# Ln and Exp of one activation table set for roots and sigmoids, and pooled sums made in four quarters of the partitions

## The chip, the cores and the metric

One core of one Trainium2 chip runs the whole program in one launch. The metric is the device time of that launch in microseconds, taken as the median of several runs. The profile and the trace come from one further execution by the hardware profiler.

## What is computed

The reference takes 16 images of 64 channels by 64x64 pixels and gives 64 tokens of 64 channels for each. Cut to what matters here:

```python
# tokens: every 8x8 window of pixels is pooled by an attention of 8 heads whose query is the window's mean
q = x.reshape(b, d, gw, GS, gh, GS).mean(axis=(3, 5))
attn = softmax(scores);  ctx = einsum('bhqk,bhkd->bhqd', attn, vp);  h = q + ctx @ Wo.T + bo
# attention over the 64 tokens, between layer norms: (x - mean) * rsqrt(var + eps)
h = h + layernorm(attn(layernorm(layernorm(h))))
# product-key memory: top 16 of 64 twice, top 16 of the sums, rows gathered from two tables of 32768 rows
k = einsum('bnhk,bnhkd->bnhd', kv_scores, keys_table[ind]);  v = the same of values_table
h = h + causal_attention(q, k, v) @ Wo
# differential attention: a norm by head, and gates
out = (out - mu) * rsqrt(var + eps) * ln_gamma + ln_beta
h = h + ((out * (1 - LAMBDA_INIT)) * sigmoid(x @ Wg + bg)) @ Wout + bout
# feed-forward on the better half of the tokens; gelu in its tanh form is z * sigmoid(2 * 0.798 * (z + 0.0447 z^3))
h = h + scatter(gelu(sel @ w1 + b1) @ w2 * weight)
```

## The kernel before

Two images are one pair, whose 128 tokens lie on the 128 partitions; there are eight pairs. Everything is fp32 but for some masks. The work of a pair is cut into `front` (pooling, first attention, the key scores), `search` (the top-k searches and the list of row numbers), `gather` (128 indirect DMAs for a pair, each of which fetches one row of the tables for every partition), `rows` (the gathered rows, weighted and summed by TensorE, in eight chunks of 16 DMAs), and `back` (memory attention, differential attention, feed-forward, output).

Each engine runs its own program of these parts. The order is written by hand: every part is a Python generator, `in_turns` takes one step of each in turn, and semaphores tie the engines together. The prologue runs `front(0)` alone, then `search(0)` in two halves. `gather` on GpSimd (POOL, L442 to L464) waits for the row numbers (`s_idx`, set after L1134 on VectorE) and, from the second pair on, for the chunk's place in `gath` to be free (`s_gu`). A loop then runs `front(i + 2)`, `search(i + 1)`, `back(i - 1)` and `rows(i)` interleaved, while POOL gathers. After the loop `back(pairs - 2)` runs with `rows(pairs - 1)`, and last `back(pairs - 1)` runs alone, after the last gather.

In `front`, the pooled sums (L515 to L523) are 32 products for each pair: the turned x tile of a window pair, 128x128, is loaded as weights, and 32 columns of `probT_a` stream through it. Each fp32 product is two instructions of TensorE in the trace. The result is 128x32 with channels on the partitions. ScalarE copies it to `y_a` (L806), and L527 multiplies it by the value weights. SyncE reloads `xw` and `xT` for the next pair once `s_ya` says that L520 is done (L437).

A layer norm (`normalize`, L976) takes mean and variance on VectorE, Sqrt of the variance on ScalarE (`deviation`, L810, and L901, L933, L939), and then on VectorE a reciprocal (L983, L1260) and a scaling (L984, L1261). The gates' sigmoid is Exp on ScalarE (L916), then an addition and a reciprocal on VectorE (L1257, L1258); gelu has the same three steps (L947, L1289, L1290).

Sqrt and Exp lie in different activation tables, so ScalarE has table loads between them, put in automatically; where a part runs alone (`alone=True`), a dummy activation on `table_seed` (`preload`, L780) draws them ahead.

Of the kernel before, what the change touches and what calls it, by code (L numbers as in the profile page):

```python
# [21 lines left out]
ALU = mybir.AluOpType  # L22
ACT = mybir.ActivationFunctionType
AX = mybir.AxisListType

P = 128
# [3 lines left out]
GW = 8  # L30
# [5 lines left out]
D3 = 32  # L36
HID = 256
KEEP = N // 2 - 1
EPS = 1e-5
NEG = -1e30  # L40
LOWEST = -3.0e38
# [9 lines left out]
GELU_C = 2.0 * 0.7978845608028654  # L51
# [57 lines left out]
def vit_tower_kernel(nc, a, out):  # L109
    pairs = a["xw"].shape[0] // P  # L110
    with ExitStack() as ctx:
        def sb(name, shape, dt=F32):
            return ctx.enter_context(nc.sbuf_tensor(name, shape, dt))

        def sem(name):
            return ctx.enter_context(nc.semaphore(name))
# [9 lines left out]
        ident, ident2, m8, m16 = part("ident"), part("ident2"), part("m8"), part("m16")  # L126
# [40 lines left out]
        probT_a = sb("probT_a", [P, 1024])  # L167
        y_a = prob_a
        z_a = q_exp
        ctx_a = sb("ctx_a", [P, N])  # L170
# [78 lines left out]
        table_seed = sb("table_seed", [P, 1])  # L249
        s3 = sp2[:, :].rearrange("p (h x) -> p h x", x=P)  # L250
# [49 lines left out]
        s_ya = sem("pool_sums")  # L300
        s_yac = sem("pool_sums_copied")
        s_za = sem("pool_values")
        s_ctx = sem("pool_context")
        s_tok = sem("tokens")
        s_varf = sem("front_variances")
        s_stdf = sem("front_deviations")
        s_hh = sem("attn_input")
# [55 lines left out]
        s_wo = sem("memory_projected")  # L363
        s_varb = sem("back_variances")
        s_stdb = sem("back_deviations")
        s_xb = sem("back_input")
# [5 lines left out]
        s_g3e = sem("diff_gates_in")  # L372
        s_g3x = sem("diff_gates_exps")
        s_s3 = sem("diff_scores")
# [11 lines left out]
        s_ge = sem("gelu_arguments")  # L386
        s_gx = sem("gelu_exps")
        s_gl = sem("gelu_done")
# [92 lines left out]
        def _(eng):  # L481
            def front(p):
# [33 lines left out]
                for gw in range(GW):  # L516
                    eng.wait_ge(s_ptac, 2 * p + gw // 4 + 1)
                    for q in range(4):
                        u = (gw * 4 + q) * 32
                        ins = eng.matmul(FB[2 + u // 512][:, u % 512:u % 512 + 32], xT[:, gw, q * P:(q + 1) * P],  # L520
                                         probT_a[:, u:u + 32], start=True, stop=True)
                    if gw % 4 == 3:
                        ins.then_inc(s_ya, 1)  # L523
                yield
                for n in range(2):
                    eng.wait_ge(s_yac, 2 * p + n + 1)
                    eng.matmul(FB[n][:, :], wvT[:, :], y_a[:, n * 512:(n + 1) * 512], start=True, stop=True)\  # L527
                       .then_inc(s_za, 1)
# [247 lines left out]
        def _(eng):  # L776
            def copy(o, i, s, scale=1.0):
                eng.activation(o, i, ACT.Copy, scale=scale).then_inc(s, 1)  # L778

            def preload(func):  # L780

                eng.activation(table_seed[:, :], eps[:, :], func)

            def front(p, alone=False):
                yield
# [15 lines left out]
                if alone:  # L801
                    preload(ACT.Sqrt)
# [12 lines left out]
                yield  # L815
                deviation(2)
                if alone:
                    preload(ACT.Exp)
                yield
# [11 lines left out]
                copy(o1T[:, :], FB[3][0:C, 0:P], s_o1c)  # L831
                if alone:
                    preload(ACT.Sqrt)
                yield
                deviation(3)
                yield
                deviation(4)
                if alone:
                    preload(ACT.Exp)
                yield  # L840
# [33 lines left out]

            def back(p, alone=False):
                eng.wait_ge(s_qb, p + 1)
# [19 lines left out]
                copy(o2T[:, :], BB[0][:, :], s_o2c)  # L896
                if alone:
                    preload(ACT.Sqrt)
                yield
                eng.wait_ge(s_varb, 3 * p + 1)  # L900
                eng.activation(std_b[:, 0:1], mv_b[:, 1:2], ACT.Sqrt, bias=eps[:, :]).then_inc(s_stdb, 1)  # L901
# [3 lines left out]
                if alone:  # L905
                    preload(ACT.Exp)
                yield
# [19 lines left out]
                for n in range(2):  # L927
                    copy(a3T[:, n * 512:(n + 1) * 512], BB[1 + n][:, :], s_a3tc)
                if alone:
                    preload(ACT.Sqrt)  # L930
                yield
                eng.wait_ge(s_varb, 3 * p + 2)
                eng.activation(std_b[:, :], mean3[:, :], ACT.Sqrt, bias=eps[:, :], scale=1.0 / D3).then_inc(s_stdb, 1)  # L933
                yield
# [3 lines left out]
                eng.wait_ge(s_varb, 3 * p + 3)  # L938
                eng.activation(std_b[:, 0:1], mv_b[:, 1:2], ACT.Sqrt, bias=eps[:, :]).then_inc(s_stdb, 1)  # L939
# [3 lines left out]
                if alone:  # L943
                    preload(ACT.Exp)
                yield
                eng.wait_ge(s_ge, p + 1)
                eng.activation(z1b[:, :], z1b[:, :], ACT.Exp, scale=-GELU_C).then_inc(s_gx, 1)  # L947
                yield
# [8 lines left out]
            eng.wait_ge(s_cf, 16)  # L957
            preload(ACT.Exp)
            in_turns(front(0, alone=True))
            in_turns(search(0, 0))  # L960
# [9 lines left out]
            in_turns(back(pairs - 2), rows(pairs - 1))  # L970
            in_turns(back(pairs - 1, alone=True))
            eng.wait_ge(s_st, 16 * (pairs + 1))

        @block.vector
        def _(eng):
            def normalize(step, p, k, n, o, i, stats, mv, std, s_var, s_std):  # L976

                step(eng.bn_stats(stats[:, :], i), apart=True)
                eng.bn_aggr(mv[:, :], stats[:, :]).then_inc(s_var, 1)
                yield  # L980
                eng.wait_ge(s_var, n * p + k)
                eng.wait_ge(s_std, n * p + k)
                step(eng.reciprocal(std[:, 0:1], std[:, 0:1]))  # L983
                return eng.tensor_scalar(o, i, mv[:, 0:1], std[:, 0:1], ALU.subtract, ALU.mult)  # L984

            def front(p):
# [40 lines left out]
                for n in range(2):  # L1027
                    eng.wait_ge(s_za, 2 * p + n + 1)
                    ins = eng.tensor_tensor(z_a[:, n * 512:(n + 1) * 512].rearrange("p (g r) -> p g r", r=16),  # L1029
                                            FB[n][:, :].rearrange("p (g r) -> p g r", r=16),  # L1030
                                            bc(m8[:, :], [32], [1]), ALU.mult)
# [164 lines left out]
            def back(p):  # L1196
# [166 lines left out]
SETUP_STEPS = 4  # L1363
FRONT_STEPS = 29
SEARCH_STEPS = 33
FIRST_STEPS = 24
BACK_STEPS = 39

# [97 lines left out]
```

## Time and profile before

| | us |
|---|---|
| median of 3 runs | 1495.5 |
| lowest and highest run | 1491.22, 1496.24 |
| the profiled execution, its own time | 1495.97 |
| span of the profiled execution | 1494.2 |

| engine | busy, us | share of the span |
|---|---|---|
| GpSimd (POOL) | 1001.9 | 67% |
| VectorE (DVE) | 728.5 | 49% |
| TensorE (PE) | 726.9 | 49% |
| ScalarE (ACT) | 353.0 | 24% |

Busy time is an average over stages; which engine sets the end of a stage is read from the timeline and from the waits. All times in the rows are counted from the start of the span. In a row of the timeline the bracket at the end gives how long the engine had been idle and what ended that; no bracket means that it had been busy or idle for a very short time. The ends of TensorE's matmuls are modelled, so two neighbours may overlap a little.

### The profile page before, as it was taken

To read this page: it belongs to the slowest core of one execution; us is meant where nothing else is said; L and a number is where in the kernel's file an instruction comes from. 1 tells how busy PE (TensorE), PEld (TensorE's weight loads), DVE (VectorE), ACT (ScalarE), POOL (GpSimd) and SP (SyncE) were. 2 spreads that over 40 slices of the span, in tenths; PEclk is the share of its full clock that TensorE was granted. 3 is DMA by queue.
4 is the path that set the end of the run, shared out by engine and by line. 5 is a ranking of instruction groups with operands and counts; after the bars stand their busy time and mean duration, and the time that the engine had idled before them with its cause. 6 is when DMAs were issued, how large, how long until landed. Compare 5 with 4: busy or idle time off the path is not lost. (4 is left out here: it accounts for less than half of the span.)

```text
span 1494.2 us, 16407 instructions
## 1 busy us (share of the span) xinstructions
PE 726.9 (49%) x4952; PEld 527.2 (35%) x4952; DVE 728.5 (49%) x2969; ACT 353.0 (24%) x998; POOL 1001.9 (67%) x1037
## 2 busy tenths in 40 slices
PE   4512731866657753576256651675236212622253
PEld 3401520646345542364235431544123102421132
DVE  3276266268569664565357554656236500222015
ACT  2200210223433330234013420343024100400032
POOL 0017777777777777777777777777777777777710
PEclk9555555556665655556556555666555555555555
DMA  5201411231411411141113211111111111111100
GB/s 208 113 6 51 166 52 49 87 129 51 163 51 51 162 51 55 51 161 52 54 50 118 96 52 52 51 49 53 53 52 51 51 54 51 53 53 53 53 9 1
DMA packets 37884, 105.33 MB, mean 70 GB/s; under 512 B 17968, under 2 KB 17968, under 8 KB 34480
## 3 DMA queue, kind: packets, MB, share of 16 engines
q0 software_dynamic: 32768, 67.17, 15.6%
q1 hardware_dynamic: 3456, 33.56, 5.6%
q10 hardware_dynamic: 1584, 3.82, 0.7%
q14 instruction: 57, 0.47, 0.1%
q8 instruction: 19, 0.31, 0.1%
HBM read 104.22 MB, written 0.26 MB: 70 GB/s over the span
## 5 line engine op out<-in xcount | busy, mean ns | idle before, releaser
L462 POOL DMA_INDIRECT gath<-in_table,idx_live x1024 | 999.1, 976 | 317.2 <-issue 307.2
L608 PE MATMUL sums<-gath,w_live 128*32 128x128 f32 x2048 | 129.6, 402 | 404.5 <-DMA gath<-in_table,idx_live 404.5
L608 PEld LDWEIGHTS sums<-gath,w_live 128*32 128x32 f32 x2048 | 73.4, 153 | 451.7 <-DMA gath<-in_table,idx_live 416.2
L1207 DVE TENSOR_REDUCE max<-back 128x4 f32<-128x512 f32 x16 | 10.9, 690 | 209.4 <-PE back L651 209.0
L520 PE MATMUL front<-probT_a,xT 128*128 128x32 f32 x512 | 94.8, 363 | 0.0
L520 PEld LDWEIGHTS front<-probT_a,xT 128*128 128x128 f32 x512 | 94.3, 290 | 0.9 <-issue 0.9
L454 POOL COPY idx_live<-idx_stage 128x64 uint32<-128x64 uint32 x2 | 0.5, 240 | 104.8 <-DVE idx_stage L1134 104.8
L778 ACT ACTIVATE k_exp<-back 64x512 f32<-64x512 f32 x16 | 8.6, 584 | 238.6 <-PE back L639 238.6
L920 ACT ACTIVATE sp<-back,max 128x128 f32<-128x128 f32 x128 | 44.9, 391 | 24.9 <-DVE max L1230 24.8
L660 PE MATMUL back<-packed,sp 128*128 128x128 f32 x64 | 16.3, 430 | 59.6 <-DVE sp L1213 59.6
L995 DVE TENSOR_REDUCE qsum<-xw 128x32 f32<-128x2048 f32 x16 | 35.9, 2280 | 16.9 <-issue 13.8
L591 PE MATMUL front<-packed,fidx 64*64 64x64 f32 x64 | 5.8, 323 | 76.7 <-DVE fexp L1124 76.7
L1029 DVE TENSOR_TENSOR q_exp<-front,packed 128x512 f32<-128x512 f32 x16 | 11.1, 692 | 64.8 <-PE front L527 64.8
L705 PE MATMUL back<-k_exp,q3T 128*128 128x512 f32 x64 | 41.1, 729 | 0.0
L1118 DVE TENSOR_REDUCE fidx<-sims 128x16 f32<-128x800 f32 (+1 forms) x42 | 39.1, 930 | 1.4
L1115 DVE TENSOR_TENSOR sims<-pos,packed 128x800 f32<-128x800 f32 (+1 forms) x42 | 39.0, 929 | 0.9
L1004 DVE TENSOR_SCALAR qp<-front,packed 128x64 f32<-128x64 f32 x8 | 2.3, 284 | 73.7 <-PE front L486 73.7
L1230 DVE TENSOR_REDUCE max<-back 128x4 f32<-128x512 f32 x32 | 22.1, 692 | 32.4 <-PE back L705 32.4
L778 ACT ACTIVATE prob_a<-sums 128x512 f32<-128x512 f32 x16 | 9.5, 591 | 109.7 <-PE sums L608 109.7
L651 PE MATMUL back<-kv,k_exp 64*128 64x128 f32 x128 | 35.0, 428 | 0.0
L778 ACT ACTIVATE sp<-back 128x512 f32<-128x512 f32 x32 | 18.2, 596 | 70.0 <-PE back L660 38.4
L660 PEld LDWEIGHTS back<-packed,sp 128*128 128x128 f32 x64 | 11.7, 218 | 62.9 <-DVE sp L1213 62.3
(277 smaller groups left out, 1816.5 us busy)
## 6 DMA issues: line engine op xcount, KB each, us to landing
xw<-in_xw SPq DMA_DIRECT2D x16, 1024.0 KB, 6.6
xT<-in_xT SPq DMA_DIRECT2D x8, 2048.0 KB, 14.3
gath<-in_table,idx_live POOLq DMA_INDIRECT x1024
packed<-in_packed ACTq DMA_DIRECT2D x1, 1665.5 KB, 19.9
packed<-in_packed ACTq DMA_DIRECT2D x1, 1320.5 KB, 11.5
packed<-in_packed ACTq DMA_DIRECT2D x1, 490.0 KB, 6.3
out_h<-out_sb ACTq DMA_DIRECT2D x8, 32.0 KB
```

The costliest lines, as they stand in the source:

```text
L462: eng.indirect_dma_start(gath[:, t, :], None, a["table"], bass.IndirectOffsetOnAxis(idx_live[:, side, t:t + 1], axis=0))\
L520: ins = eng.matmul(FB[2 + u // 512][:, u % 512:u % 512 + 32], xT[:, gw, q * P:(q + 1) * P], probT_a[:, u:u + 32], start=True, stop=True)
L608: ins = eng.matmul(sums[g:g + 32, c % 4 * P:(c % 4 + 1) * P], w_live[:, lo:lo + 32], gath[:, t, :], start=(t % 4 == 0), stop=(t % 4 == 3))
L651: ins = eng.matmul(BB[1 + n][:, h % 4 * P:(h % 4 + 1) * P], qc[:, h * P:(h + 1) * P], kv[0:C, :, h], start=False, stop=(h % 4 == 3))
L660: ins = eng.transpose(BB[1 + h // 4][:, h % 4 * P:(h % 4 + 1) * P], s2[:, h * P:(h + 1) * P], ident[:, :])
L705: eng.matmul(BB[n % 3][:, :], q3T[:, m * P:(m + 1) * P], k_exp[:, m, half * 4:half * 4 + 4, :], start=False, stop=True).then_inc(s_s3, 1)
L778: eng.activation(o, i, ACT.Copy, scale=scale).then_inc(s, 1)
L920: ins = eng.activation(s3[:, h, :], BB[h // 4 % 3][:, h % 4 * P:(h % 4 + 1) * P], ACT.Exp, bias=max3[:, h:h + 1], accum_out=sum3[:, h:h + 1])
L995: ins = eng.tensor_reduce(qsum[:, n * 32:(n + 1) * 32], xw[:, n * 2048:(n + 1) * 2048].rearrange("p (w x) -> p w x", w=32), AX.X, ALU.add)
L1115: step(eng.tensor_tensor(o, bc(pos[:, h:h + n, j:j + 8], [nc_], [3]), bc(places_of[:, :], [n, 8], [1, 2]), ALU.is_equal))
L1118: step(eng.tensor_reduce(fidx[:, :].rearrange("p (h j) -> p h j", h=NH)[:, h:h + n, j:j + 8], o, AX.X, ALU.add))
L1230: eng.tensor_reduce(max3[:, 4 * n:4 * n + 4], BB[n % 3][:, :].rearrange("p (h x) -> p h x", h=4), AX.X, ALU.max, negate=True).then_inc(s_m ...
```

## The change

It has two parts. First, the pooled sums swap their operands: 32 columns of `probT_a` are the weights and the 128 columns of the x tile stream, and the four products of a window group go to four quarters of the partitions (32 rows each). The result has its rows and columns exchanged, so it is copied (`yT_a`, which lies on `qk`), turned by eight TensorE transposes, and copied again to `y_a`. Second, a root's reciprocal is Exp(-0.5 Ln(var + eps)) and a sigmoid is Exp(-Ln(1 + Exp(-x))), all on ScalarE; VectorE's reciprocals and additions for them go, and so do the dummy activations. One table set that holds Ln, Exp and Copy is loaded by hand at the start, which drops all automatic loads.

```diff
 # TensorE, front
-                        ins = eng.matmul(FB[2 + u // 512][:, u % 512:u % 512 + 32], xT[:, gw, q * P:(q + 1) * P],
-                                         probT_a[:, u:u + 32], start=True, stop=True)
+                        ins = eng.matmul(FB[2 + gw // 4][32 * q:32 * q + 32, gw % 4 * P:(gw % 4 + 1) * P],
+                                         probT_a[:, u:u + 32], xT[:, gw, q * P:(q + 1) * P], start=True, stop=True)
                     if gw % 4 == 3:
                         ins.then_inc(s_ya, 1)
                 yield
+                for gw in range(GW):
+                    if gw % 4 == 0:
+                        eng.wait_ge(s_yac, 2 * p + gw // 4 + 1)
+                        eng.nop(nofuse=True)
+                    ins = eng.transpose(FB[gw // 4][:, gw % 4 * P:(gw % 4 + 1) * P], yT_a[:, gw * P:(gw + 1) * P],
+                                        ident[:, :])
+                    if gw % 4 == 3:
+                        ins.then_inc(s_yt, 1)
                 for n in range(2):
-                    eng.wait_ge(s_yac, 2 * p + n + 1)
-                    eng.matmul(FB[n][:, :], wvT[:, :], y_a[:, n * 512:(n + 1) * 512], start=True, stop=True)\
+                    eng.wait_ge(s_ytc, 2 * p + n + 1)
+                    eng.matmul(FB[2 + n][:, :], wvT[:, :], y_a[:, n * 512:(n + 1) * 512], start=True, stop=True)\
                        .then_inc(s_za, 1)
 # ScalarE, front
                 for n in range(2):
                     eng.wait_ge(s_ya, 2 * p + n + 1)
-                    copy(y_a[:, n * 512:(n + 1) * 512], FB[2 + n][:, :], s_yac)
-                yield
+                    copy(yT_a[:, n * 512:(n + 1) * 512], FB[2 + n][:, :], s_yac)
+                yield
+                for n in range(2):
+                    eng.wait_ge(s_yt, 2 * p + n + 1)
+                    copy(y_a[:, n * 512:(n + 1) * 512], FB[n][:, :], s_ytc)
                 yield
                 def deviation(k):
                     eng.wait_ge(s_varf, 4 * p + k)
-                    eng.activation(std_f[:, :], mv_f[:, 1:2], ACT.Sqrt, bias=eps[:, :]).then_inc(s_stdf, 1)
+                    eng.activation(std_f[:, :], mv_f[:, 1:2], ACT.Ln, bias=eps[:, :]).then_inc(s_lnf, 1)
+                    eng.wait_ge(s_lnf, 4 * p + k)
+                    eng.activation(std_f[:, :], std_f[:, :], ACT.Exp, scale=-0.5).then_inc(s_stdf, 1)
...
 # ScalarE, back: the gates; gelu the same on z1b, and three roots like deviation
                 eng.wait_ge(s_g3e, p + 1)
+                eng.activation(g3[:, :], g3[:, :], ACT.Exp, scale=-1.0).then_inc(s_g3l, 1)
+                eng.wait_ge(s_g3l, 2 * p + 1)
+                eng.activation(g3[:, :], g3[:, :], ACT.Ln, bias=1.0).then_inc(s_g3l, 1)
+                eng.wait_ge(s_g3l, 2 * p + 2)
                 eng.activation(g3[:, :], g3[:, :], ACT.Exp, scale=-1.0).then_inc(s_g3x, 1)
...
 # ScalarE, start
                 eng.wait_ge(s_cf, 16)
-            preload(ACT.Exp)
-            in_turns(front(0, alone=True))
+
+            eng.add_instruction(mybir.InstLoadActFuncSet(name=nc.get_next_instruction_name(),
+                                                         act_func_set_id=LN_EXP_COPY, ins=[], outs=[]))
+            in_turns(front(0))
...
 # VectorE
-                step(eng.reciprocal(std[:, 0:1], std[:, 0:1]))
...
                 eng.wait_ge(s_g3x, p + 1)
-                step(eng.tensor_scalar(g3[:, :], g3[:, :], 1.0, None, ALU.add))
-                step(eng.reciprocal(g3[:, :], g3[:, :]))
                 eng.wait_ge(s_stdb, 3 * p + 2)
-                step(eng.reciprocal(std_b[:, :], std_b[:, :]))
...
                 eng.wait_ge(s_gx, p + 1)
-                step(eng.tensor_scalar(z1b[:, :], z1b[:, :], 1.0, None, ALU.add))
-                step(eng.reciprocal(z1b[:, :], z1b[:, :]))
```

## Rows read from the trace of the kernel before

**Rows 1.** Page, groups of instructions: busy us, mean ns | idle before, releaser.

```profile
L462 POOL DMA_INDIRECT gath<-in_table,idx_live x1024 | 999.1, 976 | 317.2 <-issue 307.2
```

**Rows 2.** Timeline of POOL, first and last of the gathers: start us, us, instruction.

```profile
105.30 0.23 POOL L454 COPY idx_live<-idx_stage 128x64 uint32<-128x64 uint32 x1 [104.84 <-DVE idx_stage L1134]
...
1423.32 0.94 POOL L462 DMA_INDIRECT gath<-in_table,idx_live  x1 [0.30 <-issue]
```

**Rows 3.** Timeline of VectorE and of POOL, row numbers of pair 1.

```profile
255.41 0.29 DVE L1134 CAST idx_stage<-front 128x128 uint32<-128x128 f32 x1 [10.37 <-PE front L591]
...
271.65 0.29 POOL L447 COPY idx_live<-idx_stage 128x128 uint32<-128x128 uint32 x1
```

**Rows 4.** Windows of the gathers alone, pairs 1, 6, 7: stretch, us, busy (count), clock, DMA.

```profile
272.00:438.10 166.10, 126.51 (x128) 0.61 0.30 102
...
1099.00:1263.00 164.00, 124.34 (x128) 0.52 0.18 52
1264.00:1425.00 161.00, 121.48 (x128) 0.52 0.18 52
```

**Rows 5.** Timeline of TensorE, prologue, around the pooled sums.

```profile
33.34 1.12 PE L510 MATMUL front<-packed,prob_a 128*128 128x128 f32 x4 [1.00 <-DVE prob_a L1023]
34.25 13.70 PE L520 MATMUL front<-probT_a,xT 128*128 128x32 f32 x64
47.76 3.76 PE L527 MATMUL front<-prob_a,packed 128*128 128x512 f32 x4
```

**Rows 6.** Windows of L520 alone: stretch, us, PE busy, weight loads busy, granted clock.

```profile
34.00:48.00 14.00, 13.70 (x64) 13.78 (x64) 0.50 0.00 0
```

**Rows 7.** Windows of L503 alone, front of pair 2, columns as in rows 6.

```profile
270.00:276.00 6.00, 3.87 (x64) 2.77 (x64) 0.54 0.18 51
```

**Rows 8.** Timeline of TensorE, second half of L503 in a later front.

```profile
470.24 1.08 PE L503 MATMUL front<-xw,qk 128*32 128x128 f32 x32
```

**Rows 9.** Timeline of TensorE and ScalarE, tail: four transposes and the copy behind.

```profile
1427.66 1.11 PE L617 MATMUL sums<-packed,prob_a 128*128 128x128 f32 x4 [0.72 <-ACT prob_a L778]
1428.81 0.60 ACT L778 ACTIVATE kv<-sums 128x512 f32<-128x512 f32 x1 [1.21 <-PE sums L617]
```

**Rows 10.** Timeline of ScalarE and VectorE, prologue: a root, and a small Exp.

```profile
56.07 0.29 ACT L812 ACTIVATE std_f<-mv_f,packed 128x1 f32<-128x1 f32 x1 [7.49 <-DVE mv_f L979]
56.47 0.16 DVE L983 RECIPROCAL std_f<-std_f 128x1 f32<-128x1 f32 x1 [0.43 <-ACT std_f L812]
56.67 0.32 DVE L984 TENSOR_SCALAR xn_f<-h_f,mv_f,std_f 128x64 f32<-128x64 f32 x1
...
131.36 0.20 ACT L963 ACTIVATE lexp<-lsum 128x2 f32<-128x2 f32 x1 [11.47 <-DVE lsum L1335]
```

**Rows 11.** Timeline of TensorE and ScalarE, prologue, around the last dummy activation.

```profile
71.82 0.39 PE L563 MATMUL front<-packed,xn_f 128*64 128x128 f32 x1 [4.17 <-DVE xn_f L984]
...
72.48 0.25 ACT L778 ACTIVATE xcT<-front 64x128 f32<-64x128 f32 x1
```

**Rows 12.** Timeline of ScalarE, tail: the gates' Exp and the next work.

```profile
1453.10 0.48 ACT L916 ACTIVATE g<-g 128x256 f32<-128x256 f32 x1
1456.48 0.37 ACT L920 ACTIVATE sp<-back,max 128x128 f32<-128x128 f32 x1 [2.90 <-DVE max L1230]
```

**Rows 13.** Timeline of VectorE and ScalarE, tail: the norm by head and the gates.

```profile
1473.00 0.42 DVE L1255 TENSOR_TENSOR o<-o,packed 128x256 f32<-128x256 f32 x1
1473.12 0.30 ACT L933 ACTIVATE std_b<-mean,packed 128x8 f32<-128x8 f32 x1 [4.20 <-DVE mean L1252]
...
1475.80 0.42 DVE L1261 TENSOR_TENSOR o<-o,std_b 128x256 f32<-128x256 f32 x1
```

**Rows 14.** Timeline of ScalarE and VectorE, tail: gelu.

```profile
1486.29 0.42 ACT L947 ACTIVATE g<-g 128x256 f32<-128x256 f32 x1 [2.44 <-DVE g L1282]
...
1487.53 1.75 DVE L1290 RECIPROCAL g<-g 128x256 f32<-128x256 f32 x1
1489.31 0.43 DVE L1291 TENSOR_TENSOR q3T<-q3T,g 128x256 f32<-128x256 f32 x1
```

More of the change, by code:

```diff
@@ L39 @@
 EPS = 1e-5
+LN_EXP_COPY = 6
 NEG = -1e30
@@ L168, in vit_tower_kernel @@
         y_a = prob_a
+        yT_a = qk
         z_a = q_exp
@@ L248, in vit_tower_kernel @@
         sums_sb = prob_a[:, 0:512]
-        table_seed = sb("table_seed", [P, 1])
         s3 = sp2[:, :].rearrange("p (h x) -> p h x", x=P)
@@ L301, in vit_tower_kernel @@
         s_yac = sem("pool_sums_copied")
+        s_yt = sem("pool_sums_turned")
+        s_ytc = sem("pool_sums_turned_copied")
         s_za = sem("pool_values")
@@ L305, in vit_tower_kernel @@
         s_varf = sem("front_variances")
+        s_lnf = sem("front_logarithms")
         s_stdf = sem("front_deviations")
@@ L364, in vit_tower_kernel @@
         s_varb = sem("back_variances")
+        s_lnb = sem("back_logarithms")
         s_stdb = sem("back_deviations")
@@ L372, in vit_tower_kernel @@
         s_g3e = sem("diff_gates_in")
-        s_g3x = sem("diff_gates_exps")
+        s_g3l = sem("diff_gates_logarithms")
+        s_g3x = sem("diff_gates_ready")
         s_s3 = sem("diff_scores")
@@ L386, in vit_tower_kernel @@
         s_ge = sem("gelu_arguments")
-        s_gx = sem("gelu_exps")
+        s_gxl = sem("gelu_logarithms")
+        s_gx = sem("gelu_factors")
         s_gl = sem("gelu_done")
@@ L778, in copy, with front @@
                 eng.activation(o, i, ACT.Copy, scale=scale).then_inc(s, 1)
-            def preload(func):
-                eng.activation(table_seed[:, :], eps[:, :], func)
-            def front(p, alone=False):
+            def front(p):
                 yield
@@ L800, in front @@
                     copy(probT_a[:, n * 512:(n + 1) * 512], FB[n][:, :], s_ptac)
-                if alone:
-                    preload(ACT.Sqrt)
                 yield
@@ L816, in front @@
                 deviation(2)
-                if alone:
-                    preload(ACT.Exp)
                 yield
@@ L831, in front @@
                 copy(o1T[:, :], FB[3][0:C, 0:P], s_o1c)
-                if alone:
-                    preload(ACT.Sqrt)
                 yield
@@ L837, in front @@
                 deviation(4)
-                if alone:
-                    preload(ACT.Exp)
                 yield
@@ L873, in rows, with back @@
                 copy_turned(p, 0)
-            def back(p, alone=False):
+            def back(p):
                 eng.wait_ge(s_qb, p + 1)
@@ L896, in back @@
                 copy(o2T[:, :], BB[0][:, :], s_o2c)
-                if alone:
-                    preload(ACT.Sqrt)
                 yield
                 eng.wait_ge(s_varb, 3 * p + 1)
-                eng.activation(std_b[:, 0:1], mv_b[:, 1:2], ACT.Sqrt, bias=eps[:, :]).then_inc(s_stdb, 1)
+                eng.activation(std_b[:, 0:1], mv_b[:, 1:2], ACT.Ln, bias=eps[:, :]).then_inc(s_lnb, 1)
+                eng.wait_ge(s_lnb, 3 * p + 1)
+                eng.activation(std_b[:, 0:1], std_b[:, 0:1], ACT.Exp, scale=-0.5).then_inc(s_stdb, 1)
                 yield
@@ L904, in back @@
                 copy(xbT[:, :], BB[2][0:C, 0:P], s_xbtc)
-                if alone:
-                    preload(ACT.Exp)
                 yield
@@ L928, in back @@
                     copy(a3T[:, n * 512:(n + 1) * 512], BB[1 + n][:, :], s_a3tc)
-                if alone:
-                    preload(ACT.Sqrt)
                 yield
                 eng.wait_ge(s_varb, 3 * p + 2)
-                eng.activation(std_b[:, :], mean3[:, :], ACT.Sqrt, bias=eps[:, :], scale=1.0 / D3).then_inc(s_stdb, 1)
+                eng.activation(std_b[:, :], mean3[:, :], ACT.Ln, bias=eps[:, :], scale=1.0 / D3).then_inc(s_lnb, 1)
+                eng.wait_ge(s_lnb, 3 * p + 2)
+                eng.activation(std_b[:, :], std_b[:, :], ACT.Exp, scale=-0.5).then_inc(s_stdb, 1)
                 yield
@@ L938, in back @@
                 eng.wait_ge(s_varb, 3 * p + 3)
-                eng.activation(std_b[:, 0:1], mv_b[:, 1:2], ACT.Sqrt, bias=eps[:, :]).then_inc(s_stdb, 1)
+                eng.activation(std_b[:, 0:1], mv_b[:, 1:2], ACT.Ln, bias=eps[:, :]).then_inc(s_lnb, 1)
+                eng.wait_ge(s_lnb, 3 * p + 3)
+                eng.activation(std_b[:, 0:1], std_b[:, 0:1], ACT.Exp, scale=-0.5).then_inc(s_stdb, 1)
                 yield
@@ L942, in back @@
                 copy(xbT[:, :], BB[0][0:C, 0:P], s_xbtc)
-                if alone:
-                    preload(ACT.Exp)
                 yield
                 eng.wait_ge(s_ge, p + 1)
-                eng.activation(z1b[:, :], z1b[:, :], ACT.Exp, scale=-GELU_C).then_inc(s_gx, 1)
+                eng.activation(z1b[:, :], z1b[:, :], ACT.Exp, scale=-GELU_C).then_inc(s_gxl, 1)
+                eng.wait_ge(s_gxl, 2 * p + 1)
+                eng.activation(z1b[:, :], z1b[:, :], ACT.Ln, bias=1.0).then_inc(s_gxl, 1)
+                eng.wait_ge(s_gxl, 2 * p + 2)
+                eng.activation(z1b[:, :], z1b[:, :], ACT.Exp, scale=-1.0).then_inc(s_gx, 1)
                 yield
@@ L970, in _ @@
             in_turns(back(pairs - 2), rows(pairs - 1))
-            in_turns(back(pairs - 1, alone=True))
+            in_turns(back(pairs - 1))
             eng.wait_ge(s_st, 16 * (pairs + 1))
@@ L1029, in front @@
                     ins = eng.tensor_tensor(z_a[:, n * 512:(n + 1) * 512].rearrange("p (g r) -> p g r", r=16),
-                                            FB[n][:, :].rearrange("p (g r) -> p g r", r=16),
+                                            FB[2 + n][:, :].rearrange("p (g r) -> p g r", r=16),
                                             bc(m8[:, :], [32], [1]), ALU.mult)
@@ L1363 @@
 SETUP_STEPS = 4
-FRONT_STEPS = 29
+FRONT_STEPS = 25
 SEARCH_STEPS = 33
 FIRST_STEPS = 24
-BACK_STEPS = 39
+BACK_STEPS = 32
 _OUT = ((16, 64, 64), "float32")
```

1 line of the change is left out of this document (removed).

## Prediction

> **What bounds the kernel now.** I read the page's groups first. POOL's line there [rows 1] has 1024 gathers of 0.976 us with 317.2 us idle before them, of which 307.2 us is its own issue: 0.30 us before each gather. So nearly no gather waits for another engine. The timeline of POOL then shows where this stream lies [rows 2]: POOL is idle until 105.30 us, waiting for the first row numbers, and issues its last gather at 1423.32 us, which ends at 1424.26. The span (1494.2) is thus three stretches in a row: a prologue of 105.3 us, a stream of 1319.0 us that POOL paces by itself, and a tail of 1494.2 - 1424.3 = 69.9 us, in which the last pair's `back` runs alone. A microsecond saved on TensorE, VectorE or ScalarE counts once if it lies on the prologue's or the tail's path, and not at all in the stream as long as POOL is fed. So each part of the change is priced three times: in `front(0)`, in the stream, and in `back(7)`.
>
> How well POOL is fed is seen in the row numbers. The tightest pair is 1: ready at 255.41 + 0.29 = 255.7, taken at 271.65, a slack of 16 us [rows 3].
>
> **The change in the stream.** Here I take no gain and no loss. The swapped sums take TensorE time off each front; ScalarE's table loads inside the loop go as well. Against that, TensorE now waits in one turn for two copies of ScalarE instead of one (`s_yac` before the transposes, `s_ytc` before L527). Behind these waits are queued the `rows` and `back` steps of that turn. Each costs some microseconds of lateness at most, with the 16 us of slack in front of POOL. VectorE's wait for the roots moves from a reciprocal to the scaling and has the same releaser. Were the cover gone, each microsecond of lateness beyond it would move the end by one.
>
> The other thing that could change in the stream is the length of a gather. Among pairs 0 to 6 the 128 gathers of pair 1 took longest, 126.51 us, and those of pair 6 least, 124.34; pair 7's took 121.48 [rows 4]. Pair 7's stretch has no `front` and no `search` beside it, but it has a whole `back` with both long reciprocals, of 1.75 us as L1290 [rows 14], and still a gather takes 0.949 us, against 0.94 of a single one [rows 2]. So what VectorE loses by the change is not what lengthens gathers; the long ones come from work that stays. Only their chance meetings are drawn anew. Pairs 0 to 6 took 999.1 - 121.5 = 877.6 us [rows 1, 4]; all seven at 126.51 would make 8 us more, all at 124.34 7 us less. Seven at one end is far from what they did, so I take 0 and put half of that, +-4 us, in the range.
>
> The Trainium skill (SBUF — State Buffer, the part on its two sides) says that VectorE in a two-port mode, or with two SBUF inputs against a GpSimd operation that reads SBUF, shares a port pair with GpSimd as an exclusive lock: who starts first has it for the whole instruction. If the removed operations were of that kind, the stream would shrink; this case's pair 7 does not bear that out for them. What it would give is a rival below.
>
> **The pooled sums in the prologue.** Now: the 64 instructions of L520 run from 34.25 to 47.95 at a granted clock of 0.50, 0.214 us each, with the weight loads busy all the while (13.78 us) [rows 5, 6]: each loads a 128x128 tile to stream 32 columns. L527 starts at 47.76.
>
> After: the form is that of L503, which stands in the same front: 32 weight columns, 128 streamed columns, four quarters. Its 64 instructions took 3.87 us at clock 0.54 [rows 7], including the turn from a full-width product into quarters and back. At the faster clock a half took 1.08 us [rows 8], so 2.16 for both. I take 3.87, as L520 ran throughout at 0.50, the lower level of 1.2 GHz. From the end of the transposes before (33.34 + 1.12 = 34.46) the sums then end at 34.46 + 3.87 = 38.33. The added path takes a bank's four transposes at 1.11, 0.04 to a copy and the copy at 0.60 [rows 9], and 0.11 from ScalarE to its follower [rows 10]. The first copy is hidden behind the second half's products. The second ends at 38.33 + 0.04 + 0.60 = 38.97, with the first bank's transposes beside it (to 39.44); the second bank's run from 39.08 to 40.19. The first bank's second copy ends at 39.44 + 0.04 + 0.60 = 40.08, so L527 starts at about 40.19. The second bank's copy ends at 40.8, ahead of L527's second half. Gain: 47.76 - 40.19 = 7.6 us; with the faster clock 1.7 more. ScalarE is free for the copies: the next work that it waits for is the variance at 56.07 [rows 10]. SyncE's loads for the next pair, released by `s_ya`, start 9.6 us earlier; no row waits for them.
>
> By the Trainium skill (TensorEngine Tiling (Array Packing), sections on speedup and key properties), 32 columns allow up to four times the rate, and a change of tiling mode drains TensorE. Estimated from that page, the sums would take 13.70 / 4 = 3.4 us plus two drains; the row's 3.87 holds the drains, and the two differ by half a microsecond.
>
> **The roots.** Now: Sqrt at 56.07 for 0.29, 0.11 to the reciprocal at 56.47, and the scaling at 56.67: 0.60 in all [rows 10]. After: Ln, for which no row exists, at Sqrt's 0.29 (same operands); 0.11 to a follower that waits, taken also for ScalarE waiting for itself; Exp without a bias tile at 0.20 as the small Exp [rows 10]; 0.11 to VectorE: 0.71, so +0.1 us for each root. Ends: +0 if ScalarE waits for itself for nothing, +0.2 if Exp costs 0.29. `front(0)` has four on its path: +0.4. Queued behind the added wait are copies whose inputs come from that root, so nothing else is delayed. The dummy activations lie in ScalarE's idle time but for the last: TensorE ends at 71.82 + 0.39 = 72.21 and the copy starts at 72.48 [rows 11], 0.2 late. That goes. The one load by hand falls at about 7 us, with the first copy due at 20.
>
> Prologue: -7.6 + 0.4 - 0.2 = **-7.4 us**, and POOL starts by that much earlier.
>
> **The tail.** Two roots on the path (L901, L939): +0.2. The gates: ScalarE's Exp runs at 1453.10 for 0.48 [rows 12]; Ln and a second Exp at the same price and 0.1 between end at 1454.8. ScalarE's next work waits for VectorE until 1456.48, 1.7 us of cover; without it that much would go on the path. On VectorE, L1261 now starts at 1475.80 [rows 13]; after, it waits for the root: L933 at 1473.12 + 0.30 + 0.11 + 0.20 + 0.11 = 1473.84, as L1255 ends at 1473.42. Gain 1.96. Gelu: the Exp starts at 1486.29 [rows 14]; three activations of 0.42 to 0.48 with 0.1 between and 0.11 to VectorE give 1486.29 + 0.42 + 0.1 + 0.45 + 0.1 + 0.42 + 0.11 = 1487.89, against L1291 at 1489.31. Gain 1.4. What is late next is still VectorE, with the ranks behind L1291. Tail: +0.2 - 1.96 - 1.4 = **-3.2 us**, with ends at -2.6 and -3.7.
>
> **Sum.** -7.4 - 3.2 = -10.6 us. Against the profiled execution's own 1495.97 that is 1485.4; it stood 0.47 above the median, so against the median of 1495.5 it is **1484.9 us**, 0.7% faster. A difference of 0.3% (4.5 us) is about what a measurement of this kernel tells from none.
>
> **Rivals.** (a) The quarters don't run side by side, so the change doesn't do what it says: 64 instructions at 0.214 make 13.7, and with the 1.86 of turning and copying L527 starts at 34.46 + 13.7 + 1.86 = 50.0, 2.3 later than now. With +0.2 for the roots and -3.2 in the tail that is 1494.8, no difference. L503's row speaks against it: that form runs 64 in 3.87 [rows 7]. (b) Slower: each product in a quarter waits for the one before to end. A full-width instruction of 128 columns measured alone, as L563, lasts 0.39 [rows 11]; 64 of these are 25.0 us, 11.3 over those of (a): 1506.1. It makes the kernel slower from sums of 14.4 us on. The same row speaks against it. (c) The removed reciprocals did hold POOL back: seven pairs with two of 1.75 us [rows 14] are 24.5 us less stream, 1460.4. Pair 7's row is against it: two would be 3.5 us of its 121.48, and 128 gathers at 0.94 are already 120.3 [rows 2, 4]. (d) The gathers meet VectorE's large operations more often, by more than the 4 us that I allow: 1491 to 1495.
>
> **Chances.** Forecast 0.86; (a) 0.03; (b) 0.03; (c) 0.02; (d) 0.06. The range takes in the sums at the faster clock (-1.7), the roots' and the tail's ends (+-0.9), the stream (+-4), and the runs before, which lie 4.3 below to 0.7 above their median: 1479 to 1491. Faster by over 0.3% 0.88, within 0.3% 0.09, slower 0.03.
>
> **What would show it.** Right: POOL's first copy near 98 us, not 105.3; L520's 64 instructions in about 4 us with eight transposes behind; L527 at 40; L1261 0.8 us after L1255's start; the last gather to the end of the span in 66.7 us; no table load after the first; POOL's gathers 994 to 1004 us in all. Wrong: a gather that waits for row numbers or for PE; quarters that start only as others end; gathers of 128 below 121 us or above 127.

## The result, and the profile after

The changed kernel took 1476.2 us (median of 4 runs, 1474.45 to 1478.25), and the kernel before, in the same comparison, 1495.3. The ratio is 0.9886, with a 95% interval of 0.987 to 0.9901: 17.0 us less, between 14.8 and 19.4. The forecast was 10.6 us less. The sign was right, the size too small by more than a third, and the time lies 2.8 us below the range.

The profiled execution divides at the same three places as the one before [rows 2]. The timeline of GpSimd in the changed kernel: its first copy, and its last gather.

```profile
94.26 0.23 POOL L461 COPY idx_live<-idx_stage 128x64 uint32<-128x64 uint32 x1 [93.80 <-DVE idx_stage L1149]
...
1407.18 0.94 POOL L469 DMA_INDIRECT gath<-in_table,idx_live  x1 [0.30 <-issue]
```

With the span of 1476.4 us that makes:

| us | before | after | difference | forecast |
|---|---|---|---|---|
| prologue, to GpSimd's first copy | 105.30 | 94.26 | -11.0 | -7.4 |
| stream, to the end of the last gather | 1318.96 | 1313.86 | -5.1 | 0 +-4 |
| tail | 69.94 | 68.28 | -1.7 | -3.2 |

The page's line of the gathers answers to [rows 1]. The idle time is the same 317.2 us, so no gather waits for anything new, and the 5.1 us of the stream are 5.1 us of shorter gathers.

```profile
L469 POOL DMA_INDIRECT gath<-in_table,idx_live x1024 | 994.0, 971 | 317.2 <-issue 307.2
```

In the prologue, the timeline of TensorE around the pooled sums answers to [rows 5].

```profile
33.48 1.11 PE L517 MATMUL front<-packed,prob_a 128*128 128x128 f32 x4 [0.55 <-DVE prob_a L1038]
34.52 3.47 PE L527 MATMUL front<-xT,probT_a 128*32 128x128 f32 x64
37.92 0.66 PE L536 MATMUL front<-packed,qk 128*128 128x128 f32 x4
38.81 0.63 PE L536 MATMUL front<-packed,qk 128*128 128x128 f32 x4 [0.23 <-ACT qk L793]
39.27 1.98 PE L542 MATMUL front<-prob_a,packed 128*128 128x512 f32 x4
```

The sums took 3.47 us instead of 13.70. But what follows changed as well: four transposes took 0.66 and not the 1.11 of [rows 9], and the values' product, whose instructions are the same four as before, took 1.98 instead of 3.76. Windows of that product alone in each kernel (stretch, its length, busy of TensorE, of its weight loads, granted clock, DMA) say why. Before:

```profile
47.00:52.00 5.00, 3.76 (x4) 1.22 (x4) 0.50 0.57 185
```

After, in the fronts of pairs 0, 1 and 2:

```profile
39.00:42.00 3.00, 1.98 (x4) 0.60 (x4) 1.00 0.89 295
149.00:152.00 3.00, 1.98 (x4) 0.60 (x4) 1.00 0.97 311
270.00:273.00 3.00, 1.98 (x4) 0.68 (x4) 1.00 0.94 281
```

TensorE's granted clock is 0.50 in the first and 1.00 in the others, its lower and its higher level (1.2 and 2.4 GHz). Before, the 13.70 us of sums left it low; now it is high behind them.

A root, in the timeline of ScalarE and VectorE, answers to [rows 10].

```profile
45.34 0.29 ACT L824 ACTIVATE std_f<-mv_f,packed 128x1 f32<-128x1 f32 x1 [5.27 <-DVE mv_f L995]
45.67 0.20 ACT L826 ACTIVATE std_f<-std_f 128x1 f32<-128x1 f32 x1
45.98 0.31 DVE L999 TENSOR_SCALAR xn_f<-h_f,mv_f,std_f 128x64 f32<-128x64 f32 x1 [0.67 <-ACT std_f L826]
```

Ln costs what Sqrt did (0.29), and ScalarE goes on 0.04 us later though it waits for itself: 45.34 to 45.98 is 0.64 us, where the old form took 0.60.

In the tail, the norm by head and gelu answer to [rows 13, 14].

```profile
1458.81 0.41 DVE L1270 TENSOR_TENSOR o<-o,packed 128x256 f32<-128x256 f32 x1
1458.93 0.30 ACT L941 ACTIVATE std_b<-mean,packed 128x8 f32<-128x8 f32 x1 [5.71 <-DVE mean L1267]
1459.26 0.21 ACT L943 ACTIVATE std_b<-std_b 128x8 f32<-128x8 f32 x1
1459.60 0.43 DVE L1273 TENSOR_TENSOR o<-o,std_b 128x256 f32<-128x256 f32 x1 [0.38 <-ACT std_b L943]
...
1470.12 0.42 ACT L957 ACTIVATE g<-g 128x256 f32<-128x256 f32 x1 [3.95 <-DVE g L1294]
1470.57 0.42 ACT L959 ACTIVATE g<-g 128x256 f32<-128x256 f32 x1
1471.02 0.42 ACT L961 ACTIVATE g<-g 128x256 f32<-128x256 f32 x1
1471.53 0.42 DVE L1301 TENSOR_TENSOR q3T<-q3T,g 128x256 f32<-128x256 f32 x1 [0.54 <-ACT g L961]
```

The scaling follows 0.79 us behind its VectorE neighbour where 2.80 lay between them, 2.0 less; gelu's product follows 1.41 behind the first Exp instead of 3.02, 1.6 less. That is more than the tail as a whole gained, so this pair of traces must lose elsewhere. Half of that is in a line that the change does not touch: the memory projection, before (L677) and after (L692).

```profile
1443.12 1.10 PE L677 MATMUL back<-packed,o2T 128*128 128x64 f32 x8 [0.70 <-ACT o2T L778]
```

```profile
1426.96 1.97 PE L692 MATMUL back<-packed,o2T 128*128 128x64 f32 x8 [0.70 <-ACT o2T L793]
```

Eight instructions of one shape, 1.10 and 1.97 us. It is not the change: a second trace of the kernel before has 1.97 here too, and several kernels with the logarithms have 1.10. One pair of traces can't price a tail, so the experiments' traces were read for it as well.

### The profile page after: what moved, and what is told of

The parts are those of the page before. It is cut to its first block, busy times and chain, and to the rows that moved or that the text cites. A ratio compares the mean times of both kernels' runs of the same rounds, so it can differ in the third digit from the quotient of the medians.

```text
span 1476.4 us, 16426 instructions
## 1 busy us (share of the span) xinstructions
PE 655.7 (44%) x5016; PEld 450.1 (30%) x5016; DVE 688.2 (47%) x2881; ACT 289.6 (20%) x1019; POOL 996.8 (68%) x1037
## 3 DMA queue, kind: packets, MB, share of 16 engines
q0 software_dynamic: 32768, 67.17, 16.3%
## 4 chain that ended last, share of the span: by engine, by line
POOL 66%; issue 22%; PE 4%; DVE 3%; DMA 2%; ACT 1%; POOLq 0%; DVEq 0%; SPq 0%
POOL gath L469 66%; DMA gath<-in_table,idx_live 1%; DMA xw<-in_xw 1%; PE back L720 0%; PE back L666 0%; PE front L591 0%; PE front L497 0%; PE front L510 0%; PE back L731 0%; PE front L527 0%; PE front L500 0%; ACT sp L930 0%; DVE gath L1132 0%; DVE fidx L1133 0%; ACT sp L894 0%
## 5 line engine op out<-in xcount | busy, mean ns | idle before, releaser
L469 POOL DMA_INDIRECT gath<-in_table,idx_live x1024 | 994.0, 971 | 317.2 <-issue 307.2
L1245 DVE TENSOR_REDUCE max<-back 128x4 f32<-128x512 f32 x32 | 22.1, 691 | 34.1 <-PE back L720 34.1
L542 PE MATMUL front<-prob_a,packed 128*128 128x512 f32 x32 | 24.7, 915 | 29.6 <-ACT prob_a L793 29.6
L793 ACT ACTIVATE qk<-front 128x512 f32<-128x512 f32 x32 | 19.1, 597 | 86.6 <-PE front L497 76.6
## 6 DMA issues: line engine op xcount, KB each, us to landing
packed<-in_packed ACTq DMA_DIRECT2D x1, 1320.5 KB, 11.7
```

The costliest lines, as they stand in the source:

```text
L469: eng.indirect_dma_start(gath[:, t, :], None, a["table"], bass.IndirectOffsetOnAxis(idx_live[:, side, t:t + 1], axis=0))\
L542: eng.matmul(FB[2 + n][:, :], wvT[:, :], y_a[:, n * 512:(n + 1) * 512], start=True, stop=True)\
L1245: eng.tensor_reduce(max3[:, 4 * n:4 * n + 4], BB[n % 3][:, :].rearrange("p (h x) -> p h x", h=4), AX.X, ALU.max, negate=True).then_inc(s_m ...
```

## The experiments

Each of the two kernels was run and profiled once more, with this expected:

> The kernel before, profiled once more. Theory, the clock falls at moments of its own: the prologue moves by some us between 100 and 106, and the tail by 1 to 2 us, with the granted clock of those stretches. Rival, the clock follows the kernel's own order of work: prologue 105.3 and tail 69.9 again within 0.3 us. Gathers: 999 within 4 us by chance meetings, 999 within 0.5 us if they are fixed by the program.

> The kernel after, profiled once more. Theory, the clock falls at moments of its own: prologue between 94 and 98 us, tail between 66 and 69, with the granted clock of those stretches. Rival, the clock follows the kernel's own order of work: prologue 94.3 and tail 68.3 again within 0.3 us. Gathers: 994 within 4 us by chance meetings, 994 within 0.5 us if they are fixed by the program.

They took 1495.26 and 1474.01 us. In the traces the stages were 104.73, 1316.94 and 71.83 us before, and 90.19, 1314.34 and 67.67 after: the tail's difference is now 4.2. So neither a prologue nor a tail repeats within 0.3 us. The after kernel's prologue is 4.1 shorter than in its first trace. 3.5 of that lie ahead of the changed work, where the programs are the same: the first attention's scores ran faster in this execution (L510, timeline of TensorE).

```profile
23.70 1.08 PE L510 MATMUL front<-xw,qk 128*32 128x128 f32 x32
```

The first trace has 1.94 us for these 32 instructions. So from here on the prologue is read as a path from the start of the pooled sums to the row numbers in `idx_stage`.

**One part at a time.** The first kernel has the quarters alone, with Sqrt, reciprocals and automatic loads as before. The second has the logarithms alone, with the old sums.

```diff
 # e1_quarters, on the kernel before: only
+    FB[2 + gw // 4][32 * q:32 * q + 32, ...], probT_a[:, u:u + 32], xT[:, gw, q * P:(q + 1) * P]
 # e2_lnexp, on the kernel after: back to
+    FB[2 + u // 512][:, u % 512:u % 512 + 32], xT[:, gw, q * P:(q + 1) * P], probT_a[:, u:u + 32]
```

> The pooled sums in quarters alone, with Sqrt, reciprocals and automatic table loads as in the kernel before. Theory: the prologue (start to POOL's first copy) falls from 105.3 us to 97.7 if the pooled sums and what follows run at a granted clock of 0.50, and to about 94 if the clock is up at 1.00 there as in the trace after; the tail stays at 69.9 within 1 us. What shortened the stream of gathers by 5.1 us in the trace after (busy 999.1 to 994.0) is the new chance of meetings with VectorE's large operations: gathers between 991 and 1004 us. Rival: it was the removed reciprocals and additions: then the gathers take 999 again here. Time 1482 to 1488.

> Ln and Exp of one table set alone, with the pooled sums as before. Theory: the prologue stays at 105 us, the tail falls by 3.5 us at equal clock (to 66.4); gathers anywhere between 991 and 1004 us. Time 1490 to 1494. Rival, that VectorE's removed reciprocals and additions lengthened the gathers: 994 us here, and 1486 to 1487.

The quarters alone took 1480.97 us, ratio 0.9922 (0.9897 to 0.9947), 11.7 us less; the logarithms alone 1489.69, ratio 0.997 (0.9958 to 0.9982), 4.5 less. The sum is 16.2, and both together gave 17.0: the parts add. The prologue with the quarters alone, 91.37 us, is shorter than both expected values (97.7 and 94), since the scores ran faster in this trace too: its sums start at 30.92 us and not near 34.5. The quarters gave more than the 7.6 that they were priced at (7.9 to 15.4 by the interval). The logarithms were priced at 3.2 in the tail less 0.2 in the prologue, which lies inside their interval (2.7 to 6.3).

**Where the quarters gain.** They were put into the first front alone, and into all the others alone.

```diff
+        def quarters(p):
+            first = isinstance(p, int) and p == 0
+            return first        # e4_first_only
+            return not first    # e5_all_but_first
```

> The kernel before with the pooled sums in quarters in the first front alone; the seven later fronts keep the old form. Theory, the gain of the quarters lies in the prologue alone, since POOL paces everything after it: 10 to 11.5 us less than before (1482 to 1484), prologue 91 to 95 us, stream as before (1316 to 1319). Rival, part of it comes from the loop's fronts (shorter turns, other meetings with the gathers): 7.5 us at most here.

> The kernel before with the pooled sums in quarters in every front but the first. Theory, none of this is on the path: prologue 104 to 106 us, stream 1316 to 1319, time within 2 us of before. Rival, the loop's fronts bring part of the gain: 3 to 5 us less, with the stream below 1315.

In the first front alone: 1484.19 us, ratio 0.9946 (0.9927 to 0.9964), 8.1 less. In all but the first: 1491.05, ratio 0.9987 (0.997 to 1.0004), not told from no change. The 8.1 lies between the 10 to 11.5 that was expected and the 7.5 of its rival, and the interval (5.4 to 10.9) holds values of either, but the trace decides: its prologue is 94.65 us and its stream 1316.8, as long as with the old form. So the gain is the prologue's, as the prediction had it; for the seven fronts beside the stream the best estimate is 1.9 us, with zero inside the interval. These kernels also hold both forms in one execution. TensorE's timeline of the first (L528, L543 new form, in front 0; L550, L557 old form, in front 1):

```profile
34.63 3.49 PE L528 MATMUL front<-xT,probT_a 128*32 128x128 f32 x64
...
39.40 1.98 PE L543 MATMUL front<-prob_a,packed 128*128 128x512 f32 x4
...
142.14 13.70 PE L550 MATMUL front<-probT_a,xT 128*128 128x32 f32 x64
155.65 3.76 PE L557 MATMUL front<-prob_a,packed 128*128 128x512 f32 x4
```

And of the second, where the forms change places:

```profile
34.24 13.70 PE L550 MATMUL front<-probT_a,xT 128*128 128x32 f32 x64
47.74 3.38 PE L557 MATMUL front<-prob_a,packed 128*128 128x512 f32 x4
...
151.79 2.52 PE L528 MATMUL front<-xT,probT_a 128*32 128x128 f32 x64
...
155.60 1.98 PE L543 MATMUL front<-prob_a,packed 128*128 128x512 f32 x4
```

In these fronts the values' product follows the form of the sums and not the place or the run. Over all traces, in the fronts of pairs 0 to 2, it took 3.27 to 3.76 us in 12 of 12 behind old sums, and 1.98 or 1.99 in 27 of 27 behind new ones.

From the front of pair 3 on, where the other parts of the loop run in between, this no longer holds. The kernel after, timeline of TensorE:

```profile
338.27 1.95 PE L527 MATMUL front<-xT,probT_a 128*32 128x128 f32 x64
...
348.36 3.63 PE L542 MATMUL front<-prob_a,packed 128*128 128x512 f32 x4 [5.50 <-ACT prob_a L793]
```

TensorE is idle for 5.50 us ahead of the product, waiting for the copy, and the product runs almost wholly at the lower level (granted clock 0.56 from 348.0 to 352.2 us). So it was in 45 of 45 such fronts with the new sums (3.45 to 3.78 us, behind 3.1 to 10.0 us idle); with the old sums, where it does not wait, 20 took 2.66 to 3.78. So the new sums give the product the higher level only where it follows them with next to no wait. In the stream this costs nothing that shows: the idle time of the gathers stays at 317.2 us.

**What side by side is worth.** The products of one quarter are issued one after another, so that neighbours no longer lie in different quarters.

```diff
-                for gw in range(GW):
-                    eng.wait_ge(s_ptac, 2 * p + gw // 4 + 1)
-                    for q in range(4):
+                for half in range(2):
+                    eng.wait_ge(s_ptac, 2 * p + half + 1)
+                    for q, gw in [(q, 4 * half + g) for q in range(4) for g in range(4)]:
```

> The kernel after, with the order of the 32 products changed so that four in a row go to the same quarter of the partitions; sums, copies and turning stay. Theory, the quarters save time by running side by side: the 64 instructions of the first front then take 7 us at the fast clock to 13.7 us at the slow one, not 2.4 to 3.9, and the prologue is 4 to 10 us longer than in the kernel after (98 to 104). Rival, the gain comes from the operands' swap itself (short weight loads), and the order does not matter: 2.4 to 3.9 us and a prologue of 90 to 94.

One run: 1481.34 us. TensorE's timeline, sums and product in the prologue, and the sums in a later front:

```profile
34.43 5.60 PE L527 MATMUL front<-xT,probT_a 128*32 128x128 f32 x64
...
41.31 1.98 PE L541 MATMUL front<-prob_a,packed 128*128 128x512 f32 x4
...
625.09 4.33 PE L527 MATMUL front<-xT,probT_a 128*32 128x128 f32 x64
```

5.60 instead of 3.47, and 4.33 in the later front, where the kernel after takes 1.95 for the same 64. Neither expected range holds 5.60 (7 to 13.7, or 2.4 to 3.9), and the prologue of 96.30 lies between the two as well: both causes are at work. The order matters, so the quarters do run side by side, and rival (a) falls; but most of what it would have cost is not there either. With the swap alone 13.70 becomes 5.60, part of which may be the clock, since it is high behind the 5.60 (the product's 1.98) and was low behind the 13.70; the quarters take off 2.1 more. Rival (a)'s price of 0.214 us for each serial instruction was that of a 128-column weight load, which the swap removes in any case.

**The stream.** Two kernels ask what lengthens gathers. One puts 28 reciprocals of 1.75 us (49 us in all, on squares that are no longer read) on VectorE, the other runs each of 42 comparisons of the searches twice (VectorE, two inputs in SBUF, 0.8 to 1.0 us each).

```diff
 # e7_recips, after the scaling by ln_gamma in back
+                for _ in range(4):
+                    step(eng.reciprocal(spare, spare))
 # e6_lookups2, in the search
-                    step(eng.tensor_tensor(o, ..., ALU.is_equal))
+                    for _ in range(2 if part is None else 1):
+                        step(eng.tensor_tensor(o, ..., ALU.is_equal))
```

> The kernel after with four reciprocals of 128x256 added on VectorE in each back but the last (28 of 1.75 us; they overwrite squares that are no longer read; the last back has four of one column). Theory, a reciprocal with one SBUF source does not hold a gather up: gathers take 992 to 997 us in all as in the kernel after, and a gather beside a reciprocal takes 0.94 us. Rival (c) of the prediction, it holds POOL for its length: up to 49 us more, and 24 us if each delays by half.

> The kernel after with the comparison of each lookup (VectorE, two SBUF sources, 128x800 or 128x640) made twice in the seven later searches: 42 operations of 0.93 us more, with the same result. Theory, these operations are what lengthens gathers, by about 0.3 us for each: the gathers take 8 to 16 us more than the 994 us of the kernel after. Rival, the longer gathers have another cause and only fall beside them: 994 within 3 us.

With the reciprocals, 1476.82 us in one run. The timeline of VectorE and GpSimd shows gathers inside four of them:

```profile
1305.61 7.12 DVE L1273 RECIPROCAL sq<-sq 128x256 f32<-128x256 f32 x4
...
1307.94 0.94 POOL L469 DMA_INDIRECT gath<-in_table,idx_live  x1 [0.30 <-issue]
...
1309.19 0.94 POOL L469 DMA_INDIRECT gath<-in_table,idx_live  x1 [0.30 <-issue]
1310.44 0.94 POOL L469 DMA_INDIRECT gath<-in_table,idx_live  x1 [0.30 <-issue]
```

35 gathers lay wholly inside such rows of four, with a mean of 0.944 us and none over 0.95, where the shortest of all take 0.94: a reciprocal does not hold a gather. By the page all gathers take 996.8 us, 2.8 more than in the kernel after, and as much as with either part alone; rival (c) would have asked for 49 more. Rival (c) falls.

With the doubled comparisons, 1512.62 us in one run, 36.4 above the median of the kernel after. The timeline of VectorE and GpSimd:

```profile
642.08 2.02 DVE L1131 TENSOR_TENSOR sims<-pos,packed 128x800 f32<-128x800 f32 x2
642.30 1.58 POOL L469 DMA_INDIRECT gath<-in_table,idx_live  x1 [0.30 <-issue]
644.13 0.99 DVE L1133 TENSOR_TENSOR sims<-sims,sims_b 128x800 f32<-128x800 f32 x1
644.19 1.75 POOL L469 DMA_INDIRECT gath<-in_table,idx_live  x1 [0.31 <-issue]
645.15 0.99 DVE L1134 TENSOR_REDUCE fidx<-sims 128x16 f32<-128x800 f32 x1
```

A gather that begins under such an operation takes 1.58 or 1.75 us instead of 0.94. The page's line:

```profile
L469 POOL DMA_INDIRECT gath<-in_table,idx_live x1024 | 1029.3, 1005 | 317.2 <-issue 307.2
```

1029.3 - 994.0 = 35.3 us for 42 operations, 0.84 us for each, and the idle time is unchanged. The added operations lengthen the gathers by nearly their own time, far more than the 0.3 us for each, 8 to 16 in all, that was expected. The Trainium skill (SBUF — State Buffer, "SBUF: two separate sides") has this pair: a VectorE instruction with two SBUF inputs and a GpSimd operation that reads SBUF lock each other out for a whole instruction. This trace agrees for the comparisons, and the reciprocals, with one input, show the other side of it.

**The clock from the start.** Throwaway bf16 products were put in front of `front(0)`; a second kernel has more of them, before the key scores and at two places of the last `back`.

```diff
+            def spin(o, n):
+                for _ in range(n):
+                    eng.matmul(o, mask_lb[:, :], bc(mask_rb[:, :], [4], [1]), start=True, stop=True)
...
+            spin(sums[:, :], 15)
```

> The kernel after with 15 throwaway bf16 products of 512 columns on TensorE ahead of the first front, between the masks' arrival at 7.6 us and the first real product at 15.6. Theory, TensorE's clock sets a part of the prologue, and is up from the first products on when the engine was busy ahead of them: the scores of the first front take 2.4 us, not 4.35, the prologue is 88.5 to 90 us in each profile, and the time 2 to 4 us below the kernel after (1472 to 1474). Rival, the engine's clock does not follow its own work: prologue anywhere between 90 and 95, time 1474 to 1478.

> As e8_warm_start, with throwaway products also ahead of the key scores of the first front (9), ahead of the last gathered rows (18) and behind the last scores of the tail (8), each in a stretch in which TensorE waits. Theory: the key scores' products (2.07 and 3.78 us) halve, the prologue falls to 86 to 88 us; in the tail the scores, values and output products at the fast clock take 3 to 5 us less (tail 63 to 65 us instead of 68); time 1466 to 1470. Rival, the throwaway products delay the real ones or leave the clock as it is: 1474 or more.

1476.06 us, ratio 0.9884 (0.9867 to 0.99), and 1473.48, ratio 0.9865 (0.9848 to 0.9883). Neither is told apart from the change itself, 0.9886 (0.987 to 0.9901), and the theory of either run missed. In the first the scores' two halves still took 4.35 us in all and the prologue 93.48. In the second these scores were fast, but they were so in three other traces without throwaway products; the key scores stayed at 2.07 and 3.78 us, the prologue was 91.56 and the tail 67.76. The products did not force the clock at these places, and what decides it from run to run stays open.

## Why the prediction missed

**The prologue: the step that failed.** "I take 3.87, as L520 ran throughout at 0.50, the lower level of 1.2 GHz." The error was to carry the old sums' clock through the new ones and on to what stands behind them, and to leave the values' product at its old price. In `front(0)` that clock went with the form that was being removed. In the first pair of traces the sums themselves came close (3.47); a bank's transposes took 0.66 and not 1.11, so that the product starts 4.75 us after the sums' start, where 5.73 was forecast; then the product took 1.98 and not 3.76.

Over all traces, the path from the sums' start to the row numbers was 69.35 to 70.68 us in the old form and 58.84 to 60.08 in the new one (means 69.9 and 59.4; the serial form apart): about -10.5, against the forecast -7.4. Of these 3 us, 0.7 lie in the sums (2.46 to 3.64, mean 3.1, for 3.87) and 0.5 in the copies and transposes behind them (mean 1.4 for 1.86). 1.5 lie in the product, which the forecast left as it was: from its start to VectorE's sum over its results (`ctx_a`) old traces have 4.03 to 4.52 us, new ones 2.73 to 2.75. From there to the row numbers nothing moved (mean 52.1 in both), so that the +0.2 forecast for the roots does not show either. The "1.7 more" that the prediction kept for a faster clock was meant for the sums alone; 2 of the 3 us lie behind them.

**The roots.** Priced at +0.1 each, they cost +0.04, since ScalarE waits 0.04 and not 0.11 for itself. The bounds held it. As foreseen, no table load follows the first: the trace before has 75, the trace after one.

**The tail** was priced right, though the first pair of traces hides it. Kernels with Sqrt and reciprocals have tails of 69.94, 71.83, 70.90, 71.97 and 70.82 us, mean 71.1; those with logarithms 68.46, 68.28, 67.67, 66.84, 67.55, 68.12, 67.17 and 67.76, mean 67.7. That is -3.4, against -3.2. The gates' first Exp, Ln and second Exp end at 1439.36 and ScalarE's next work starts at 1441.35, so that they are hidden as said.

**The stream.** "Here I take no gain and no loss", with 4 us either way. The pair of traces has -5.1, the longest stream of its group against the shortest of the other. Over all traces the stream is 1316.0 to 1319.0 us where one part or none is in (mean 1317.0 of six) and 1313.9 to 1316.7 where both are (mean 1315.2 of six, without the doubled comparisons): about -2, inside the +-4. Which part it comes from isn't settled: by the page, gathers take 996.8 us with either alone, 997.1 in the second trace of the kernel before, and 994.0 to 996.8 with both. The argument from pair 7, that the reciprocals do not lengthen gathers, was confirmed.

**The sum.** -10.5 - 2 - 3.4 = -15.9, inside the measured interval of -14.8 to -19.4. Not in it is the early rise of the clock: from the span's start to the sums it is 34.1 to 34.6 us in most traces and 30.9 to 31.2 in four of nine with new sums in front 0, in none of four with old ones. This is the part of the program that is the same in all, so I count it as scatter; four traces are too few to say that the old kernel never has it. Counted in, whole prologues have means of 104.5 and 92.5 (the serial form apart), and the sum would be -17.5, inside the interval too: the times do not tell the two apart. The range was narrower than its own terms, which add up to 10.9 below the forecast (1.7, 0.9, 4 and 4.3) where it reached 5.9.

**The other rivals.** (b), that each product waits for the one before, would need 25 us where 3.47 were taken. (d), more meetings, fell with a stream that did not grow.

## What to carry to other kernels

When a change removes work that leaves TensorE at its lower clock, price what stands behind it, without a wait between, at both levels, and take a duration from a row whose predecessors look like those after the change. Beside a stream that one engine paces alone, gains count in the prologue and the tail: the quarters in `front(0)` alone were worth 8 us, and in the seven others a gain that is not told from none. To shorten such a stream of gathers issued by GpSimd, look for VectorE's operations with two inputs in SBUF, which cost it 0.84 us each here (comparisons); the reciprocals, with one input, held no gather.

## What was not expected of the hardware

The granted clock that a window gives can be wrong ahead of the first change in the record. Windows of L520 alone in the second trace of the kernel before, columns as above:

```profile
34.00:48.20 14.20, 13.70 (x64) 13.78 (x64) 1.00 0.00 0
152.00:166.00 14.00, 13.70 (x64) 13.74 (x64) 0.50 0.20 54
```

The same 64 instructions took 13.70 us at a reading of 1.00 and at 0.50, and the product behind the first took 3.60, as at the lower level. The first change in this trace's record is a rise at 51.2 us, so nothing is recorded for the first window, and its 1.00 is no measurement. Where a reading and durations disagree, the durations of a known shape decide. The Trainium skill (TensorE: Matmul & The Clock Gate, "Seeing it yourself") warns that these records have been observed to be unreliable. What misleads in this trace is only the stretch ahead of the first one; in the second window reading and durations agree.

Swapping operands gave more than running side by side. For the 64 instructions in the prologue, the swap was worth 8.1 us (13.70 to 5.60, the clock's part included), and four quarters at once a further 2.1. In the fronts of pairs 3 to 7 the old form took 8.34 to 11.43 us, the swapped one in serial order 4.33, and the quarters side by side brought that down to 1.95, a factor of 2.2.
